# A GRU solved in parallel turns: one reset gate fewer per chunk, steps of h in two halves, and 71 routed tiles

**Profiler page.** How to read it: one execution, slowest core, us unless ns; L and a number is a source line. 1 busy time by engine, 2 the same in 40 slices (tenths; PEclk the granted TensorE clock), 3 DMA queues, 4 the chain that set the end, 5 groups by cost and what they waited for, 6 DMA issues and landing times. The chain is left out here.

```text
span 2098.6 us, 42840 instructions
## 1 busy us (share of the span) xinstructions
PE 1913.1 (91%) x17215; PEld 1634.9 (78%) x17215; DVE 1236.0 (59%) x2053; ACT 970.7 (46%) x1660; POOL 192.9 (9%) x244
## 2 busy tenths in 40 slices
PE   6899999999998999959989968888888888888887
PEld 5688888888877888828868848888888888888886
DVE  5562323323245555544555438888888888888887
ACT  5410111101134555522433336777777777777777
POOL 0037400000000111131312000000000000000000
PEclk9999999999999999979999979999999999999999
DMA  7587611001125444455756431111111111111111
GB/s 275 189 320 251 228 40 40 30 11 40 41 81 192 154 154 154 142 201 200 243 181 213 175 126 37 56 55 55 55 55 55 55 55 55 55 55 55 55 55 65
DMA packets 122663, 238.91 MB, mean 114 GB/s; under 512 B 26053, under 2 KB 59077, under 8 KB 116698
## 3 DMA queue, kind: packets, MB, share of 16 engines
q1 hardware_dynamic: 104026, 177.02, 24.6%
q0 software_dynamic: 18560, 60.83, 8.1%
HBM read 126.66 MB, written 111.15 MB: 113 GB/s over the span
## 5 line engine op out<-in xcount | busy, mean ns | idle before, releaser
L1317 PE MATMUL gate_b<-steps,u_hi 128*128 128x128 f16 x4096 | 255.0, 220 | 63.5 <-DVE steps L1624 59.3
L1317 PEld LDWEIGHTS gate_b<-steps,u_hi 128*128 128x128 f16 x4096 | 229.8, 98 | 87.9 <-DVE steps L1624 74.7
L1546 DVE TENSOR_TENSOR_SCAN h_b<-keep_b,gain_b 128x520 f32<-128x520 f32 (+1 forms) x224 | 278.2, 1242 | 15.4 <-DVE gain_b L1605 2.9
L619 DVE TENSOR_TENSOR work<-work,sh_factor 128x512 f32<-128x512 f32 x64 | 44.0, 688 | 348.1 <-PE sh_factor L415 328.2
L466 ACT ACTIVATE work<-sh_up 128x512 f32<-128x512 f32 x64 | 38.3, 599 | 446.5 <-PE sh_up L415 446.5
L1317 PE MATMUL gate_b<-h_b,u_hi 128*128 128x128 f16 x2560 | 164.0, 219 | 21.5 <-DVE h_b L1546 19.9
L1317 PEld LDWEIGHTS gate_b<-h_b,u_hi 128*128 128x128 f16 x2560 | 148.5, 97 | 35.7 <-DVE h_b L1546 31.3
L1476 ACT ACTIVATE cand_b<-gate_b 128x512 f32<-128x512 f32 (+1 forms) x224 | 133.9, 598 | 81.5 <-PE gate_b L1317 79.7
L1065 PE MATMUL in_bank<-in_x_lo,w_hi 128*128 128x512 f32 x384 | 153.5, 400 | 0.0
L1317 PE MATMUL gate_b<-rh_b,u_hi 128*128 128x128 f16 x2048 | 136.0, 220 | 1.1
L1317 PEld LDWEIGHTS gate_b<-rh_b,u_hi 128*128 128x128 f16 x2048 | 116.6, 98 | 15.7 <-issue 7.9
(11 more groups left out here) (248 smaller groups left out, 4397.4 us busy)
## 6 DMA issues: line engine op xcount, KB each, us to landing
share_in_b<-input_shares SPq DMA_DIRECT2D x34, 768.0 KB, 4.8
input_shares<-in_shares SPq DMA_DIRECT2D x24, 1024.0 KB, 4.0
x_sorted<-work SPq DMA_DIRECT2D x1, 18432.0 KB, 48.0
x_cols<-x_sorted SPq DMA_DIRECT2D x72, 256.0 KB, 2.6
routed_rows<-x_cols POOLq DMA_DIRECT2D x72, 256.0 KB, 2.4
work<-in_x_dram SPq DMA_DIRECT2D x8, 1024.0 KB, 5.8
work<-in_x_dram POOLq DMA_DIRECT2D x32, 256.0 KB, 3.1
shared_t<-x_cols SPq DMA_DIRECT2D x8, 1024.0 KB, 5.1
```

The costliest lines, as they stand in the source:

```text
L1317: ins = nc.tensor.matmul(to[:, m, :], weights[:, k, m * P:(m + 1) * P], columns[:, k, :], start=False, stop=m == KD - 1 and k == KD - 1, s ...
L1546: return nc.vector.tensor_tensor_scan(flat(to), flat(keep), flat(gain), 0.0, ALU.mult, ALU.add)
```

**Old kernel.**

- median of 3 runs: 2100.35 us (2098.59 to 2102.38)
- the profiled execution, its span: 2100.28 us, 2098.6 us
- mean granted TensorE clock: 0.977
- PE, DVE, ACT busy over the span: 91%, 59%, 46%
- PE, DVE, ACT busy in 1120 to 1180 us (input shares): 60.0, 35.4, 18.1 of 60 us
- PE, DVE, ACT busy in 1615 to 1718 us (GRU): 92.7, 84.6, 76.4 of 103 us

**Computes.**

```python
# layer 0: a mixture of experts over x (2, 2048, 512), 8 experts, the best 2 of each row
H = gelu(einsum('nd,ehd->enh', x_flat, rw1)); O = einsum('enh,edh->end', H, rw2)
x = x + (shared_out + einsum('end,ne->nd', O, combine)) / 3
# layer 1: a GRU along the 2048 positions, state of 512, and x + its states is the output
def step(h, xs):
    xzt, xrt, xht = xs
    z = sigmoid(xzt + h @ U_z + vz)
    r = sigmoid(xrt + h @ U_r + vr)
    hh = tanh(xht + r * h @ U + vh)
    h_new = (1.0 - z) * h + z * hh
    return h_new, h_new
```

**Change tried.** The reset gate is renewed in turns 1, 3, 4 and 5 in place of 0, 2, 3, 4 and 5. What turn 0's candidate multiplies, r * h of the guess, is made in `input_shares` with a sigmoid over the tile's reset shares and a product, stored to DRAM, and loaded beside the guess. In turns 4 to 6 the step of h is made in two instructions of half its rows each, and its matmuls wait for one half and then the other. Some squares, `turn_y`, `add_x`, `changed` and one group of products with the weights' low parts move to other places in their engines' order. The sorted rows hold 71 tiles in place of 72; 72 are still cleared.

```diff
-SLOTS = B * T * TOP_K // ROWS + E
+SLOTS = B * T * TOP_K // ROWS + E - 1
-RESETS = (0, 2, 3, 4, 5)
+RESETS = (1, 3, 4, 5)
+HALVES = 2
+CLEARED = -(-SLOTS // ROWS_CLEARED) * ROWS_CLEARED
...
@@ input_shares, sync: after the guess of tile i
+                    sp.wait_ge(rh_guessed, i + 1)
+                    for q in range(PER_TILE):
+                        sp.dma_start(g.guess_rh[i, q], rh0[:, :, q, :]).then_inc(guess_stored, 16)
@@ input_shares, scalar: after the share of block 8, ahead of split(i + 1)
                                 act.wait_ge(guessed, i)
+                                act.wait_ge(guess_stored, 2 * 16 * PER_TILE * i)
+                            nc.scalar.activation(rh0, by_time(shares[:, :, R]), ACT.Sigmoid).then_inc(reset_done, 1)
                             nc.scalar.activation(z0, by_time(shares[:, :, Z]), ACT.Sigmoid).then_inc(gates_done, 1)
@@ input_shares, vector: guess_states
                     nc.vector.tensor_tensor_scan(flat(guess), flat(keep0), flat(gain0), 0.0, ALU.mult, ALU.add
                                                  ).then_inc(guessed, 1)
+                    dve.wait_ge(reset_done, i + 1)
+                    dve.wait_ge(guessed, i + 1)
+                    nc.vector.tensor_tensor(rh0, rh0, guess[:, :, 0:TILE].rearrange("p k (q t) -> p k q t", t=CH),
+                                            ALU.mult).then_inc(rh_guessed, 1)
@@ gru, tensor: total
+                            if k == 0:
+                                pe.wait_ge(guess_loaded[b], 2 * 16 * (c + 1))
...
-                            step = rh16[b][:] if k <= EXACT else rh_step(b, k)
+                            step = guess_rh[b][:] if k == 0 else rh16[b][:] if k <= EXACT else rh_step(b, k)
...
-                            pe.wait_ge(h_step_done[b], c * FINE + k - EXACT)
-                            step = h_step(b, k)
+                            pe.wait_ge(h_step_done[b], HALVES * (c * FINE + k - EXACT - 1) + 1)
+                            add(bank[b][gate], g.u_hi[:, gate], h_step(b, k), range(KD // HALVES))
+                            pe.wait_ge(h_step_done[b], HALVES * (c * FINE + k - EXACT))
+                            add(bank[b][gate], g.u_hi[:, gate], h_step(b, k), range(KD // HALVES, KD)).then_inc(done[b], 1)
+                            return
@@ gru, tensor: turn
                         total(0, R, r_sum)
                         total(0, Z, z_sum)
+                        if k == EXACT + 1:
+                            low(1, Z, n)
                         total(1, R, r_sum)
...
                         if k == EXACT + 1:
                             low(1, C, n)
-                            low(1, Z, n)
...
-                    if k == 1 and followed:
+                    if k == 2 and followed:
                         turn_y(c)
@@ gru, scalar: turn, and the end
+                    if k == EXACT + 1 and followed:
+                        square_steps(c - 1, EXACT + 3)
                     candidate(0)
...
                     if k == 0 and followed:
+                        square_steps(c - 1, EXACT + 1)
+                    if k == 1 and followed:
                         square_steps(c - 1, EXACT + 2)
-                    if k == 1 and followed:
+                    if k == EXACT + 1 and followed:
                         keep_y(c)
-                    if k == EXACT + 1 and followed:
-                        square_steps(c - 1, EXACT + 3)
                     if k == EXACT + 2 and followed:
                         square_change(c)
-                    if k == TURNS - 1:
-                        square_steps(c, EXACT + 1)
 
                 all_chunks(act, turn)
-                square_steps(CHUNKS - 1, EXACT + 2)
                 keep_y(CHUNKS)
-                square_steps(CHUNKS - 1, EXACT + 3)
+                for k in range(1, FINE + 1):
+                    square_steps(CHUNKS - 1, EXACT + k)
                 square_change(CHUNKS)
@@ gru, vector: turn
-                    if k == 0 and followed:
+                    if k == 1 and followed:
                         add_x(c)
-                    if k == EXACT - 1 and followed:
+                    if k == EXACT and followed:
                         changed(c)
...
-                                nc.vector.tensor_tensor(h_step(b, k + 1), before(state(b, k)),
-                                                        before(h16[b] if k == EXACT else state(b, k - 1)), ALU.subtract
-                                                        ).then_inc(h_step_done[b], 1)
+                                for rows in (slice(0, KD // HALVES), slice(KD // HALVES, KD)):
+                                    nc.vector.tensor_tensor(h_step(b, k + 1)[:, rows], before(state(b, k))[:, rows],
+                                                            before(h16[b] if k == EXACT else state(b, k - 1))[:, rows],
+                                                            ALU.subtract).then_inc(h_step_done[b], 1)
```

More of the change, by code:

```diff
@@ L385, in _ @@
                 sp.wait_ge(made_empty, 1)
-                sp.dma_start(all_rows, nothing.to_broadcast([P, SLOTS // ROWS_CLEARED, ROWS_CLEARED * D])
+                sp.dma_start(all_rows, nothing.to_broadcast([P, CLEARED // ROWS_CLEARED, ROWS_CLEARED * D])
                              ).then_inc(cleared, 16)
@@ L779, in _ @@
                 for q in range(RING):
-                    pool.wait_ge(stored[q], 16 * (SLOTS // RING))
+                    pool.wait_ge(stored[q], 16 * len(range(q, SLOTS, RING)))
                 pool.wait_ge(h_turned, SLOTS)
@@ L969, in input_shares @@
         shares = sb("shares", [P, PER_TILE, 3, KD, CH])
-        z0 = x_cols[:, HELD - 1, 0:2].bitcast(F16).rearrange("p s q -> p (s q)").rearrange(
-            "p (k q t) -> p k q t", k=KD, q=PER_TILE)
+        z0, rh0 = [x_cols[:, HELD - 1, 2 * n:2 * n + 2].bitcast(F16).rearrange("p s q -> p (s q)").rearrange(
+            "p (k q t) -> p k q t", k=KD, q=PER_TILE) for n in range(2)]
         keep0, gain0, guess = [sb(n, [P, KD, TILE + 2], F16) for n in ("keep0", "gain0", "guess")]
@@ L986, in input_shares @@
         stored = sem("stored")
-        gates_done = sem("gates_done")
+        gates_done, reset_done, rh_guessed = sem("gates_done"), sem("reset_done"), sem("rh_guessed")
         cleared, gain_done, begun, guessed = sem("cleared"), sem("gain_done"), sem("begun"), sem("guessed")
@@ L1022, in _ @@
                 sp.wait_ge(stored, 3 * 16 * (TILES + 1))
-                sp.wait_ge(guess_stored, 16 * PER_TILE * TILES)
+                sp.wait_ge(guess_stored, 2 * 16 * PER_TILE * TILES)
                 sp.wait_ge(base_loaded, 16 * (TILES - 1))
@@ L1176, in guess_states @@
                     if i >= 1:
-                        dve.wait_ge(guess_stored, 16 * PER_TILE * i)
+                        dve.wait_ge(guess_stored, 2 * 16 * PER_TILE * i)
                     flat = lambda t: t[:].rearrange("p k t -> p (k t)")
@@ L1199, in _ @@
                         dve.wait_ge(stored, 3 * 16 * (i + 1))
+                        if i >= 1 and n == 1:
+                            dve.wait_ge(reset_done, i)
                         if i >= 1 and n in (KD, KD + 1):
@@ L1230, in gru @@
         long = [P, KD, ROW]
-        share_in, guess, x_add = sb("share_in", [P, 3, KD, CH]), sb("guess_in", flat, F16), sb("x_add", flat)
+        share_in, x_add = sb("share_in", [P, 3, KD, CH]), sb("x_add", flat)
+        guess, guess_rh = sb("guess_in", flat, F16), sb("guess_rh_in", flat, F16)
         keep, gain = sb("keep", long), sb("gain", long)
@@ L1260, in gru @@
         shares, guesses = g.shares.rearrange("i q p c k t -> (i q) p c k t"), g.guess.rearrange("i q p k t -> (i q) p k t")
+        guesses_rh = g.guess_rh.rearrange("i q p k t -> (i q) p k t")
         streams = range(B)
@@ L1288, in _ @@
                     sp.dma_start(guess[b][:], guesses[b * CHUNKS]).then_inc(guess_loaded[b], 16)
+                    sp.dma_start(guess_rh[b][:], guesses_rh[b * CHUNKS]).then_inc(guess_loaded[b], 16)
                 with sp.Fori(0, CHUNKS // PER_TILE) as i, sp.Fori(0, PER_TILE) as q:
@@ L1299, in _ @@
                         sp.dma_start(guess[b][:], guesses[b * CHUNKS + after_c]).then_inc(guess_loaded[b], 16)
+                        sp.dma_start(guess_rh[b][:], guesses_rh[b * CHUNKS + after_c]).then_inc(guess_loaded[b], 16)
                     for b in streams:
@@ L1308, in _, with add @@
                     sp.wait_ge(share_loaded[b], 16 * (CHUNKS + 1))
-                    sp.wait_ge(guess_loaded[b], 16 * (CHUNKS + 1))
+                    sp.wait_ge(guess_loaded[b], 2 * 16 * (CHUNKS + 1))
             @block.tensor
             def _(pe):
-                def add(to, weights, columns):
+                def add(to, weights, columns, rows=range(KD)):
                     for m in range(KD):
-                        for k in range(KD):
+                        for k in rows:
```

(29 more changed lines are left out.)

**After the run.** Faster: a run takes 0.89% less time than it did.

| | before | after |
|---|---|---|
| median | 2101.36 us (4 runs, 2098.59 to 2102.64) | 2083.02 us (4 runs, 2079.86 to 2083.61) |
| ratio | | 0.9911, 95% interval 0.9894 to 0.9929 |
| span of the profiled execution | 2098.6 us | 2081.0 us |
| mean granted TensorE clock | 0.977 | 0.975 |

The kernel became faster by 18.3 us. In the page after, the first line gives busy time, its share and the instructions; the others give tenths busy in 40 slices, and for the clock tenths of full speed.

What follows compares the result with a forecast made beforehand. TensorE's order was taken to set the GRU's pace, with short waits for VectorE in turns 4 to 6. The terms -38 - 5 + 10 + 4 - 4 gave -33 us, so 2068 us, range 2048 to 2088.

Steps and rivals of the forecast that it cites:

- The reset turns: GRU, each chunk: two reset sums fewer shorten turn 0 from 7.2 to about 4.8 us; 2.4 us per chunk, 38 us.
- Halves: GRU turns 4 to 6: half steps ready sooner, with moved squares and low products, gain 0.3 us per chunk, 5 us.
- The input shares: Input shares: new sigmoid ahead of the split costs about 1 us at 7 boundaries, 2 us at middle and end; 10 us.
- The end: Kernel's end: three squares follow the last y in place of one, costing 4 us.
- The routed tile: Routed tiles: one tile less gives back about 4 us, an estimate.
- The way to a slower kernel: GRU chunk: VectorE and ScalarE, not TensorE, already pace it, so turn 0's gain is waited away; 2108 us, chance 0.04.

**Why the prediction was right or wrong.**

The main cause of the gain is that one renewal of the reset gate per chunk is gone, and with it two sums on an engine that sets the pace in turns 0 to 2. A chunk fell from 52.25 to 50.18 us. With just the two sums put back into the new kernel, their results unused and nobody waiting for them, it took 52.03 us, and the kernel 2109.83 us in place of 2083.02. The forecast was right in its direction and in that TensorE paces these turns. Its 2068 us was 15 us too low (and from 2100.35 us its sum of -33 gives 2067): 11 us of that lie in the GRU, the rest in small amounts elsewhere.

- **The reset turns: 2.4 us per chunk forecast, 1.6 measured.** This is the step that missed. The forecast took turn 0's whole shortening, from 7.2 to 4.8 us, as gain, since TensorE has little idle time there. The work taken away was sized right: two sums were put at 1.9 us, and put back they cost 1.85. But VectorE did not keep up. In the kernel before with nothing new but the reset turns and 71 tiles, a chunk took 50.64 us, 1.6 less than 52.25. There VectorE adds x to the last chunk's states in turn 0, ahead of that turn's product of gate and candidate, which starts 0.97 us after its tanh has ended, and TensorE then waits 0.6 us for turn 0's states. The full change moves this addition to turn 1 and the wait goes away. Yet it also moves another piece of VectorE's work, the difference of the last two turns (1.29 us), into turn 3. There the product starts 0.57 us after its tanh in place of 0.03, and the interval between the scans of turns 2 and 3 grew from 6.72 to 7.26 us. So of the 2.39 us by which the interval up to turn 0's scan fell, 1.85 are left up to turn 3's.
- **Halves (each step of h in two instructions) and moves (side work at other places in the engines' order): 0.3 us per chunk forecast, 0.46 measured beside the reset turns.** For the halves the mechanism held: the first matmul on a step starts 0.48 us after the step begins, not 0.75. Their cost was put too high, at 0.15 us; a step in halves takes 0.76 us against 0.69. The Trainium skill, "VectorE: DVE Perf Modes", section "The TRN2 errata — SBUF-src ops pay a fixed extra latency per instruction", gives (N+151)/0.96 ns for an fp32 tensor_tensor add of N elements. That is 691 ns for the whole step and, as an estimate, 424 ns for a half; the trace agrees with both, at 0.69 and 0.42 us. Two halves one after the other would be 0.85 us, but the second starts before the first has ended. Removed from the new kernel, the halves cost 0.35 us per chunk and the moves 0.44; put singly beside the reset turns, they bring 0.02 and 0.11. By the trace, most of the difference is the addition of x in turn 0: with the halves but without the moves it holds turn 0's product 1.21 us behind its tanh in place of 0.97.
- **In sum the GRU gave 32 us, not 43.** Some 31 of them are 2.07 us in each of the 15 intervals between chunks, where the forecast counted 16 of 2.7.
- **The input shares: 10 us forecast, 10.2 measured**, and that the totals agree is partly luck. The new sigmoid ahead of the next tile's split was given 7 us, 1 us at each of 7 boundaries. TensorE waited 0.84 us for it at six, 5.0 us in all, and with the sigmoid behind the split the stage gave back 5.5. The rest comes with what the forecast did not name. One part is the new product on VectorE: with the sigmoid late TensorE still waits 0.3 to 0.4 us at one place per tile, and a tile takes 35.9 us against 35.3. Another is the middle of the stage, where one tile's interval remains 1.4 us longer than before (45.73 against 44.33); its cause stays open. The passage into the GRU took 1.2 us more.
- **The end: 4 us forecast, 4.4 measured.** With two squares put ahead of the last y, 3.8 us of it came back.
- **The routed tile: 4 us forecast, 2.7 measured.** Another 1.4 us were lost in stages that the forecast left out, which is within what the profiled executions of these kernels differ by there.
- **The way to a slower kernel did not come.** It was that VectorE and ScalarE already pace the chunk, with a square that holds up turn 1's reset gate. In the new kernel such a square does keep that gate from starting until it has ended, but TensorE idles only 0.12 of the 7.61 us between the scans of turns 0 and 1. What VectorE did hold up cost parts of a microsecond and not the whole gain. The 2108 us given for this way does not follow from its terms: 2100.35 us, 10 of the input shares and 4 of the end, less 4 for the tile, make 2110 before the half steps cost anything. The moves alone, in the kernel before, do end slower, 2145.57 us against 2102.71, by a route that was not forecast: the load of the next chunk's shares, late behind a store that waits for ScalarE.

**What to carry to other kernels.**

In this kernel, work taken from the engine that sets the pace was worth its own length and little more, two sums of 0.93 us each for 1.85 us. What the same change frees beyond that is kept only if the other engines' side work does not stand in the freed place, so follow the chain one turn further than the edit. When side work is moved, look at both places: one addition moved out of VectorE's way gained, and a difference moved into another turn took 0.54 us back. When work is moved out of a loop into an earlier stage, look up the slack of that stage instruction by instruction: 0.9 us of slack and a new sigmoid of 1.9 us cost TensorE 0.84 us at six of seven tile boundaries, and putting it behind what the next tile needs took that back. And before a move on one engine, look for a queue that waits for it: what else stands behind that wait may be needed sooner.

**What the runs showed of the hardware that was not expected.**

- Two VectorE instructions of 128x256 right behind each other took 0.76 us from the first's start to the second's end, where each alone took 0.42 and one of 128x512 took 0.69.
- With five reset turns, moving the side work, the copy of y among it, made the kernel 43 us slower, and the trace shows one wait of 2.6 to 4.7 us in each of 15 chunks. After 6 of these waits the first product of shares took 0.78 to 0.80 us, after the others 0.49 to 0.58. The granted clock was 0.69 in the stretch from 1730 to 1741 us around one of the 6, and the mean of the run was 0.964 against 0.977.
- The stretch ahead of the first routed tile, the same in all kernels but for one tile's rows, ended between 635.1 and 638.9 us. Differences below 4 us between two spans say little unless a stage's own marks show them.
